# Unchecked indirect writes in a scatter stage, with padding rows sent to 16 banks of table rows

### Which function is being tuned?

```python
x_col = x[col]                       # col = dst, row = src
alpha = jax.nn.sigmoid(x_col @ Wa_w + Wa_b)
neigh = x_col * alpha
aggr = jax.ops.segment_sum(neigh, row, num_segments=x.shape[0])
out = jnp.tanh(x @ Wn_w + Wn_b + (aggr @ Wg_w + Wg_b))
```

### Which lines change?

The padding rows' offset is no longer 2^22 but the number of a row behind the table, `ASIDE + 128 * (item mod 16) + partition`, so 2048 rows are added to the table and padding rows are written there. The bound is taken off the indirect write. The mask of the attention scores, which read the old offset, is made by two VectorE instructions in place of one.

```diff
+ASIDE = SPOTS + PG * ALIGN
-FAR = float(2 ** 22)
+BANKED = 16
...
+            pool.iota(lane_row_i[:], [[P, BANKED]], base=ASIDE, channel_multiplier=1).then_inc(numbered, 1)
...
-            link_up(dve.tensor_scalar(k.skip, k.cols[:, 1], float(NODES_P), FAR, ALU.is_ge, ALU.mult))
-            dve.wait_ge(numbered, 2)
+            dve.wait_ge(numbered, 3)
+            link_up(dve.tensor_copy(lane_row[:], lane_row_i[:]))
+            link_up(dve.scalar_tensor_tensor(k.skip.rearrange("p (c b) -> p c b", b=BANKED),
+                                             k.cols[:, 1].rearrange("p (c b) -> p c b", b=BANKED), float(NODES_P),
+                                             bc(lane_row[:].unsqueeze(1), [P, ITEMS // BANKED, BANKED]), ALU.is_ge, ALU.mult))
...
-            dve.scalar_tensor_tensor(k.z_type[:], k.skip, LOW / FAR, k.z_type[:], ALU.mult, ALU.add).then_inc(masked, 1)
+            dve.wait_ge(places, GS)
+            dve.tensor_scalar(k.skip, k.skip, 1.0, LOW, ALU.min, ALU.mult).then_inc(masked, 1)
+            dve.wait_ge(masked, 1)
+            dve.tensor_tensor(k.z_type[:], k.skip, k.z_type[:], ALU.add).then_inc(masked, 1)
...
                         pool.indirect_dma_start(k.table_d[:], bass.IndirectOffsetOnAxis(place[:, r, t:t + 1], 0),
-                                                rows[:, r, t, :], None, bounds_check=SPOTS - 1, oob_is_err=False
-                                                ).then_inc(landed[r], 16)
+                                                rows[:, r, t, :], None).then_inc(landed[r], 16)
...
-    k.table_d = nc.dram_tensor("message_rows", [SPOTS + PG * ALIGN, WIDE], F32).ap()
+    k.table_d = nc.dram_tensor("message_rows", [ASIDE + BANKED * P, WIDE], F32).ap()
```

More of the change, by code:

```diff
@@ L505, in stage_buckets @@
         part = c.sb("b_part", [P, 1], I32)
+        lane_row_i = c.sb("b_lane_row_i", [P, BANKED], I32)
+        lane_row = c.sb("b_lane_row", [P, BANKED])
         part_hi_i = c.sb("b_part_hi_i", [P, 1], I32)
```

### What did one profiled run look like?

One profiled execution on the slowest core, in us unless ns is written; L12 is line 12 of the kernel. 1 busy time (PEld: TensorE's weight loads), 2 busy tenths in 40 slices (PEclk: granted clock), 3 DMA queues, 4 the chain that ended last, 5 costly groups with the idle time before them and its releaser, 6 DMA issues. The chain is left out here.

```text
span 5320.2 us, 115702 instructions
## 1 busy us (share of the span) xinstructions
PE 3713.9 (70%) x23652; PEld 2778.2 (52%) x23757; DVE 3445.2 (65%) x10170; ACT 2635.1 (50%) x6674; POOL 3375.0 (63%) x3384
## 2 busy tenths in 40 slices
PE   1266666878777877887675477777777777777774
PEld 1255544666666666666565344444444444444442
DVE  3665556788878877888666655555555555555555
ACT  0121111344433434344573177777777777777774
POOL 2037777777777777777300177777777777777771
PEclk9587888999999999999997755555555555555555
DMA  3476534886688666666564533333333333333334
GB/s 112 112 165 131 117 88 118 198 206 164 159 199 207 175 159 157 163 163 163 153 181 126 121 80 76 80 77 76 75 78 75 75 79 75 75 75 77 75 74 109
DMA packets 573097, 647.70 MB, mean 122 GB/s; under 512 B 95985, under 2 KB 506674, under 8 KB 572664
## 3 DMA queue, kind: packets, MB, share of 16 engines
q1 hardware_dynamic: 401055, 397.11, 30.6%
q0 software_dynamic: 107328, 215.37, 15.9%
q10 hardware_dynamic: 64409, 32.54, 2.5%
HBM read 459.60 MB, written 197.85 MB: 124 GB/s over the span
## 5 line engine op out<-in xcount | busy, mean ns | idle before, releaser
L1166 POOL DMA_INDIRECT message_rows<-m_rows,m_place x1664 | 1717.6, 1032 | 546.4 <-issue 465.2
L1573 POOL DMA_INDIRECT g_rows<-h_rows,g_place x1664 | 1615.7, 971 | 565.9 <-issue 425.6
L1742 PE MATMUL g_ps<-g_rows,g_member 128*128 128x129 f32 x3328 | 1206.2, 495 | 439.4 <-DVE acc L1674 224.6
L1742 PEld LDWEIGHTS g_ps<-g_rows,g_member 128*128 128x128 f32 x3328 | 832.7, 311 | 736.6 <-issue 366.1
L1127 ACT COPY m_rows<-m_ps_rows 128x512 f32<-128x512 f32 x416 | 243.6, 585 | 1477.0 <-DMA message_rows<-m_rows,m_place 1141.9
L1812 ACT ACTIVATE g_member<-g_away,g_weight,g_minus 128x128 f32<-128x128 f32 x1664 | 820.0, 493 | 61.0 <-PE g_ps L1742 0.4
L1674 DVE SCALAR_TENSOR_TENSOR acc<-acc,g_shrink,g_ps 128x129 f32 x1664 | 577.5, 347 | 387.0 <-DVE acc L1674 200.4
L1095 PE MATMUL m_ps_sum<-m_back,m_match 128*128 128x128 f32 x4992 | 672.9, 285 | 146.1 <-DVE sum_rows L1020 75.9
L1095 PEld LDWEIGHTS m_ps_sum<-m_back,m_match 128*128 128x128 f32 x4992 | 603.1, 195 | 177.3 <-DVE sum_rows L1020 98.3
L1807 ACT ACTIVATE g_away<-iota,dst_cols 128x128 f32<-128x128 f32 x1664 | 644.6, 387 | 0.0
L1079 PE MATMUL m_ps_rows<-node_rows,m_member 128*128 x3328 | 529.5, 307 | 149.6 <-issue 141.0
(11 more groups left out here) (276 smaller groups left out, 4756.2 us busy)
## 6 DMA issues: line engine op xcount, KB each, us to landing
m_back<-message_rows SPq DMA_DIRECT2D x416, 387.0 KB
m_wide<-item_dst SPq DMA_DIRECT2D x416, 128.0 KB
g_wide<-item_dst SPq DMA_DIRECT2D x104, 512.0 KB
message_rows<-zero SPq DMA_DIRECT2D x392, 129.0 KB, 5.1
m_high<-item_high SPq DMA_DIRECT2D x416, 87.0 KB
message_rows<-m_rows,m_place POOLq DMA_INDIRECT x1664
g_rows<-h_rows,g_place POOLq DMA_INDIRECT x1664
pre_rows<-sum_rows ACTq DMA_DIRECT2D x14, 448.0 KB, 6.9
```

The costliest lines, as they stand in the source:

```text
L1166: pool.indirect_dma_start(k.table_d[:], bass.IndirectOffsetOnAxis(place[:, r, t:t + 1], 0), rows[:, r, t, :], None, bounds_check=SPOTS - 1 ...
L1573: pool.indirect_dma_start(rows[:, r, j, 1:D + 2], None, k.h1_d[:], bass.IndirectOffsetOnAxis(place[:, r, j:j + 1], 0)).then_inc(row_in[r], 16)
L1742: pe.matmul(ps[:, j % BANKS, 0:D + 1], member[:, j % SLOTS], rows[:, r, j, 0:D + 1], start=True, stop=True).then_inc(summed, 1)
```

### How fast was the old version?

| what | value |
|---|---|
| median of three runs | 5301.9 us |
| the profiled execution's own time | 5321.95 us |
| its span | 5320.2 us |
| GpSimd busy in the span | 3375.0 us (63%) |
| VectorE busy | 3445.2 us (65%) |
| TensorE busy | 3713.9 us (70%) |
| scatter stage, first to last indirect write | 350.2 to 2582.0 us |

### What happened to the run time?

Change in run time: -0.43%.

The changed kernel takes 5277.8 us (median of five runs, 5275.37 to 5280.26) against 5300.61 us for the kernel before on the same chip: a ratio of 0.9957, 95% interval 0.9945 to 0.9969, or about 23 us less. The profiled execution after took 5277.8 us, its span 5276.0 us; the profiled execution before lay some 20 us above its median, so the two spans may not simply be subtracted. Further down stages are compared by their own first and last instructions, and the kernel before was profiled a second time.

The account below looks back on a forecast made before the run. The prediction took GpSimd to pace the scatter stage: 43 us for the bound and 48 us for the MOVE, 91 us at most, of which it took two thirds, 60 us. It forecast 5242 us, range 5195 to 5300.

Parts of the forecast that it names:

- What a write gets shorter shortens the stage nearly one for one: Scatter stage, 350 to 2582 us: GpSimd sets the pace, so time saved on its writes shortens the stage nearly equally.
- 26 ns a write, by the unchecked reads: Scatter writes: the bound costs 26 ns each, 978 against 952 ns for the attention's unchecked reads, 43 us over 1664.
- case for a slower kernel: Scatter: 26 ns is transfer direction, MOVE hidden, padding writes delay landings ScalarE awaits; about 5315 us; chance of slower 0.08.
- The MOVE of 29 ns lies in the issue gap and goes: another 48 us: GpSimd's sequencer in the scatter: if the checked write's 29 ns MOVE lies in the issue gap and goes, 48 us saved.
- Against it stand the padding rows: Scatter stage: writes of about 12,992 padding rows, 6.7 MB, count against the gain; queues there are busy but not full.
- GpSimd's waits for VectorE's places will grow: Scatter stage: these waits, 34.2 us in 94 cases before the change, will grow as GpSimd gets faster.
- Two VectorE instructions of a few microseconds: On VectorE: two instructions, estimated at a few microseconds, count against the gain.

### Why the prediction had the side right and the size wrong

- **The main cause.** The unchecked write is 11 ns shorter on GpSimd (978 to 967 ns at the median), and GpSimd paces the scatter stage. 1664 writes times 11 ns are 18.3 us. The six profiles whose write has a bound and is 978 ns long (two of the kernel before, two of the changed kernel with a bound put back on the write, one of the kernel before with a longer table and one with only the new mask) have stages of 2220.7 to 2231.8 us, mean 2225.4; the two with unchecked writes (the changed kernel, and the same with a bound on the attention's reads) have 2208.8 and 2205.0 us, mean 2206.9: 18.5 us less. With the bound alone put back into the changed kernel the time went from a ratio of 0.9957 to 0.9987 of the kernel before, some 16 of the 23 us. The rest, 7 to 10 us, arises in the attention, whose sums take 2170.5 us in place of 2181 us, and 2174.4 us when only the mask of the scores is changed. By the profiles the two make 29 us together; the measured 23 us have an interval from 16 to 29 us.

- **"What a write gets shorter shortens the stage nearly one for one".** This held: 18.3 us of shorter writes, 18.5 us of shorter stage. It was read from GpSimd's idle time, which is issue of its own but for some 81 us of 546.4, and from ScalarE, which waits for landed writes and not the other way round.

- **"26 ns a write, by the unchecked reads".** This step failed: a term of 43 us measured 18 us. The prediction priced the bound by comparing a checked write (978 ns) with an unchecked read (952 ns). The write without its bound takes 967 ns: 11 ns are the bound's, the other 15 ns are those of a write against a read. Put on the attention's reads, a bound cost 52 ns (952 to 1004 ns), so the comparison fails in both directions. That the 26 ns might belong to the direction of the transfer stood in the prediction as its case for a slower kernel; 15 of the 26 ns did.

- **"The MOVE of 29 ns lies in the issue gap and goes: another 48 us".** This failed as well. The MOVE went and GpSimd's issue time stayed, 465.2 us with it and 466.4 us without; with the bound and its MOVE put back it was 461.6 us. The sequencer's 29 ns were hidden. The prediction had put this term under an "if", and named the hidden MOVE in its case for the other side, but still counted a share of the 48 us in its 60.

- **"Against it stand the padding rows".** They cost nothing that can be measured. Two kernels that differ only in whether the bound lets the padding rows be written took 5293.5 us (written) and 5295.69 us (left out), both 0.9987 of the kernel before. The queue moved 6.36 MB more where they are written; the prediction had worked out 6.7 MB.

- **"GpSimd's waits for VectorE's places will grow".** They did not: 38.8 us in the whole stage before, 31.9 us after.

- **"Two VectorE instructions of a few microseconds".** On the engine this held: the offset takes 1.89 us in place of 1.03 us, the mask 1.03 and 1.89 us in place of 1.88 us. What the prediction did not look for is that the mask's new form shortens the attention behind it. With only the mask changed the kernel took 0.9978 (0.9969 to 0.9987) of the kernel before. With the bound back and the offsets and mask as changed it took 0.9987 (0.9977 to 0.9996). That is 12 and 7 us, with intervals that overlap; the attention's sums themselves became 6 to 11 us shorter. The prediction gave the whole of the gain to the write; some 7 to 10 us of it are this side effect.

The sum of the prediction thus had a term of 43 us that measured 18, a term of 48 us that measured nothing, and lacked a term of 7 to 10 us. It took two thirds of the first two, 60 us; by what was measured, the two together were worth 18 us.

What stays open is how the mask's form reaches the attention. Its values stay the same (scaling by a power of two loses nothing), no line of the attention was changed, and its sums nevertheless take 2174.4 us with the new mask alone and 2170.5 to 2171.6 us with the new offsets too, in place of 2180.6 to 2181.0 us. ScalarE's wait for the weights that VectorE makes fell from 350.0 us to 343.5 us with the new mask alone, nearly all of it in the first of the four groups of each pass (3.68 to 3.41 us at the median). There a stall ahead of one of VectorE's sums fell from 0.58 to 0.31 us. A second stall of this kind, 0.56 us, fell to 0.29 us with the mask alone, and with the new offsets too it stands one sum earlier in the pass, at 0.57 us. Stalls that keep their place from pass to pass, and shift with instructions added ahead of the loop, speak for the place of the loop's code in the instruction stream. But that was argued, not shown; a kernel with instructions added that do nothing was not tried.

The traces do show that instructions are loaded all through the attention: of the 282 packets of the instruction queue, 252 fall between 3080 and 5250 us in the second profile of the kernel before. Before the first instruction of a pass VectorE is also idle for about 2.9 us, waiting for nothing that the profile shows (71.9 us in 24 passes in the kernel before, 70.9 us with the new mask alone, so this wait is not the one that changed). The Trainium skill, "Runtime: NRT & Kernel Launch", section "Instruction fetch mechanics", says that a taken branch whose target is outside the small window of loaded instructions stalls the engine until the code is fetched. The idle 2.9 us at the start of a pass would agree with that; no run here shows that VectorE waits for those packets.

### What carries over to other kernels?

Price a part of an instruction by the same instruction without it, in the same direction and place: a read that lacks the part is no measure of a write that has it. A sequencer's own instruction that the profile lists need not cost any time: here 29 ns a write went, and the gap between writes stayed. So count it only where a gap with and without it can be compared. And where an effect is a few tenths of a percent, look at the stages that were not changed as well: about a third of this gain arose in one of them.

### What did the runs show of the hardware?

- A bound on an indirect write of 128 rows of 516 bytes lengthens it on GpSimd by 11 ns (967 to 978 ns); on an indirect read of rows of the same size by 52 ns (952 to 1004 ns). The Trainium skill, "DMA: Bandwidth & Descriptors", section "SWDGE vs HWDGE vs iDMA", says that descriptors of GpSimd's transfers are computed by software on its cores. The trace agrees as far as it goes: GpSimd is busy for about a microsecond per transfer, and that time changes with the transfer's form, while padding rows left out by the bound did not shorten the write (mean 1031 ns with them written, 1032 ns with them left out). No run here shows the computing itself.
- One loop, with the same instructions on the same data, took 2180.6 to 2181.0 us in three profiles and 2170.5 to 2174.4 us in four others, in which instructions ahead of it had been changed. Of the stalls ahead of VectorE's sums at fixed places of its pass, one went from 0.58 to 0.31 us in all four, and another moved by one sum in three of them.
